# Full-width column sums for softmax and RMS-norm, and a rotary step moved one head later

### Which function is being tuned?

```python
xn = layernorm(x)                                  # x: [8, 2048, 2048], one [2048, 2048] per core
q, k, v = heads(xn @ Wq.T), heads(xn @ Wk.T), heads(xn @ Wv.T)   # 16 q heads, 4 k/v heads, D = 128
q, k = rope(rms_norm(q), rms_norm(k))              # rms_norm: q * rsqrt(mean(q*q) + 1e-6)
bias = graph_scale * (Rq @ Rk.T)                   # 12 heads of rank 32; the first 4 symmetrised
scores = where(causal, q @ k.T / sqrt(128) + bias, -inf)
attn = softmax(scores) @ v                         # exp, divided by its sum over the keys
ffn = gelu(xn @ W0.T + bias0) @ W1.T + bias1       # 2048 -> 8192 -> 2048
out = x + attn @ Wo.T + ffn
```

### What does the change do?

The two products with a column of ones (`onescS`, 128x1) become products with a 128x128 matrix of ones (`onesmS`), which leave the sum in all 128 partitions. The steps on that sum (`f_r1`, `f_r2`, `f_r3`, `f_rd1`) then work on 128 partitions instead of one, and the cast to bf16, the product with the row of ones and the copy out of PSUM are left out, in both places. In the query projections the rest of a head's rotary step (`f_qraw` to `f_qT`) is put into a function that is called one head later, behind the next head's `f_r3` (the five steps are as before, and `f_qraw` waits for its own head's `f_r3`); the scale row has two buffers for that. Nothing is changed in the layer norm, in the k projection, in the output projection and in the feed-forward part.

```diff
+    onesmS = EC(nc.sbuf_tensor("onesmS", [128, 128], BF16))
...
                 def f_dmm(e):
-                    return e.matmul(ps[2][0:1, :], onescS[:, :],
+                    return e.matmul(ps[2][:, :], onesmS[:, :],
                                     ar[:, AM_QSQ:AM_QSQ + 512], start=True, stop=True)
...
                 def f_r1(e):
-                    e.tensor_scalar(rowf[0:1, 0:512], ps[2][0:1, :], 1.0 / 128.0,
-                                    cstS[0:1, C_EPSRMS:C_EPSRMS + 1], ALU.mult, ALU.add)
+                    e.tensor_scalar(rowf[:, 0:512], ps[2][:, :], 1.0 / 128.0,
+                                    cstS[:, C_EPSRMS:C_EPSRMS + 1], ALU.mult, ALU.add)
...
                 def f_r2(e):
-                    e.reciprocal(rowf[0:1, 512:1024], rowf[0:1, 0:512])
+                    e.reciprocal(rowf[:, 512:1024], rowf[:, 0:512])
...
-                def f_r3(e):
-                    e.activation(rowf[0:1, 0:512], rowf[0:1, 512:1024], AF.Sqrt)
+                rs_o = AM_RSBC if hh % 2 == 0 else AM_RS2
+                def f_r3(e, rs_o=rs_o):
+                    e.activation(ar[:, rs_o:rs_o + 512], rowf[:, 512:1024], AF.Sqrt)
...
-                def f_r4(e):
-                    e.tensor_copy(rbf[0:1, :], rowf[0:1, 0:512])
...
-                def f_bc(e):
-                    return e.matmul(ps[2][:, :], onesrS[:, :], rbf[0:1, :],
-                                    start=True, stop=True)
...
-                def f_rsbc(e):
-                    e.tensor_copy(ar[:, AM_RSBC:AM_RSBC + 512], ps[2][:, :])
...
+                def mk_rope(hh=hh, h=h, bank=bank, par=par, rs_o=rs_o, v_r3=v_r3):
+                    def doit():
...
+                    return doit
+                if pend_rope is not None:
+                    pend_rope()
+                pend_rope = mk_rope()
+            if pend_rope is not None:
+                pend_rope()
+                pend_rope = None
...
                             def f_den(e, tt=tt, slot=slot, nt=nt):
-                                return e.matmul(ps[2][0:1, :], onescS[:, :],
+                                return e.matmul(ps[2][:, :], onesmS[:, :],
...
                 def f_rd1(e):
-                    e.reciprocal(rowf[0:1, 0:512], ps[2][0:1, :])
+                    e.reciprocal(rowf[:, 512:1024], ps[2][:, :])
                 op("vector", f_rd1, (sPE, v_avden))
-                flush("vector")
-                def f_rd2(e):
-                    e.tensor_copy(rbf[0:1, :], rowf[0:1, 0:512])
-                op("vector", f_rd2)
-                v_rd = flush("vector")
-                def f_bc2(e):
-                    return e.matmul(ps[2][:, :], onesrS[:, :], rbf[0:1, :],
-                                    start=True, stop=True)
-                v_bc2 = pe(f_bc2, (sDV, v_rd), inc=True)
-                def f_rsbc2(e):
-                    e.tensor_copy(ar[:, AM_RSBC:AM_RSBC + 512], ps[2][:, :])
-                op("vector", f_rsbc2, (sPE, v_bc2))
                 ps2_free = (sDV, flush("vector"))
                 def f_aT(e, h=h, avb=avb):
                     e.tensor_tensor(ar[:, AT_O + h * 512:AT_O + h * 512 + 512],
-                                    avb[:, :], ar[:, AM_RSBC:AM_RSBC + 512], ALU.mult)
+                                    avb[:, :], rowf[:, 512:1024], ALU.mult)
```

More of the change, by code:

```diff
@@ L62, in build @@
     d_onesr = nc.dram_tensor("onesr", [1, 128], BF16, kind="ExternalInput").ap()
+    d_onesm = nc.dram_tensor("onesm", [128, 128], BF16, kind="ExternalInput").ap()
     d_y1sp = nc.dram_tensor("y1sp", [E, S], BF16, kind="Internal").ap()
@@ L76, in build @@
     AM_O = PB_O + 4 * 512
-    TB_O = AM_O + 8 * 512
+    TB_O = AM_O + 9 * 512
     HACT_O = 0
@@ L92, in build @@
     AM_Y1 = AM_O + 6 * 512
+    AM_RS2 = AM_O + 8 * 512
     prog = {e: [] for e in ENGS}
@@ L176, in build @@
     dma("sync", onescS[:, :], d_onesc[:, :])
-    v_const = dma("sync", onesrS[:, :], d_onesr[:, :])
+    dma("sync", onesrS[:, :], d_onesr[:, :])
+    v_const = dma("sync", onesmS[:, :], d_onesm[:, :])
     def f_gshalf(e):
@@ L503, in f_r1 @@
                 def f_r1(e):
-                    e.tensor_scalar(rowf[0:1, 0:512], ps[2][0:1, :], 1.0 / 128.0,
-                                    cstS[0:1, C_EPSRMS:C_EPSRMS + 1], ALU.mult, ALU.add)
+                    e.tensor_scalar(rowf[:, 0:512], ps[2][:, :], 1.0 / 128.0,
+                                    cstS[:, C_EPSRMS:C_EPSRMS + 1], ALU.mult, ALU.add)
                 op("vector", f_r1, (sPE, v_dmm))
-                flush("vector")
+                ps2_free = (sDV, flush("vector"))
@@ L514, in build @@
                 op("scalar", f_r3, (sDV, v_r2))
                 v_r3 = flush("scalar")
-                def f_r4(e):
-                    e.tensor_copy(rbf[0:1, :], rowf[0:1, 0:512])
-                op("vector", f_r4, (sAC, v_r3))
-                v_r4 = flush("vector")
-                def f_bc(e):
-                    return e.matmul(ps[2][:, :], onesrS[:, :], rbf[0:1, :],
-                                    start=True, stop=True)
-                v_bc = pe(f_bc, (sDV, v_r4), inc=True)
-                def f_rsbc(e):
-                    e.tensor_copy(ar[:, AM_RSBC:AM_RSBC + 512], ps[2][:, :])
@@ L526, in build @@
[L526 to L554, removed]
+                def mk_rope(hh=hh, h=h, bank=bank, par=par, rs_o=rs_o, v_r3=v_r3):
+                    def doit():
+                        nonlocal qps_free
+                        def f_qraw(e, bank=bank, rs_o=rs_o):
+                            e.tensor_tensor(ar[:, AM_QRAW:AM_QRAW + 512], bank[:, :],
+                                            ar[:, rs_o:rs_o + 512], ALU.mult)
+                        op("vector", f_qraw, (sAC, v_r3))
+                        v_qraw = flush("vector")
+                        qps_free[par] = (sDV, v_qraw)
+                        def f_rot(e):
+                            return e.matmul(ps[3][:, :], rotmS[:, :],
+                                            ar[:, AM_QRAW:AM_QRAW + 512],
+                                            start=True, stop=True)
+                        v_rot = pe(f_rot, (sDV, v_qraw), inc=True)
+                        def f_t1(e):
+                            e.tensor_tensor(ar[:, AM_T1:AM_T1 + 512],
+                                            ar[:, AM_QRAW:AM_QRAW + 512],
+                                            ar[:, TB_O:TB_O + 512], ALU.mult)
+                        op("vector", f_t1)
+                        flush("vector")
+                        def f_t2(e):
+                            e.tensor_tensor(ar[:, AM_QRAW:AM_QRAW + 512], ps[3][:, :],
+                                            ar[:, TB_O + 512:TB_O + 1024], ALU.mult)
+                        op("vector", f_t2, (sPE, v_rot))
+                        flush("vector")
+                        def f_qT(e, hh=hh):
+                            e.tensor_tensor(ar[:, QT_O + hh * 512:QT_O + hh * 512 + 512],
+                                            ar[:, AM_T1:AM_T1 + 512],
+                                            ar[:, AM_QRAW:AM_QRAW + 512], ALU.add)
+                        op("vector", f_qT, qT_free[hh])
+                        qT_free[hh] = (sDV, flush("vector"))
+                    return doit
@@ L887, in _host_inputs @@
     base["onesr"] = np.ones((1, 128), BFD)
+    base["onesm"] = np.ones((128, 128), BFD)
     return base
```

### Where does the old version spend its time?

How to read it: one execution, slowest core, us unless ns; L and a number is a source line. 1 busy time by engine, 2 the same in 40 slices (tenths; PEclk the granted TensorE clock), 3 DMA queues, 4 the chain that set the end, 5 groups by cost and what they waited for, 6 DMA issues and landing times.

```text
span 6619.3 us, 43697 instructions; the slowest of 8 cores (6579.7 to 6619.3 us)
## 1 busy us (share of the span) xinstructions
PE 4325.8 (65%) x14256; PEld 1415.5 (21%) x14256; DVE 1533.9 (23%) x1997; ACT 818.6 (12%) x1201; POOL 185.3 (3%) x292
## 2 busy tenths in 40 slices
PE   1347544455646566456576567897798779878976
PEld 1112111021111211111111111342233234323332
DVE  6541244514344222323312232000000000000000
ACT  1000010101112111112021113210011001001100
POOL 0000000010000000000000000000000000000000
PEclk9767556576565755657755556998899889989988
DMA  2102313251314222225122211343344334334433
GB/s 91 51 26 66 103 64 108 86 175 41 108 51 154 84 73 99 82 86 177 59 70 91 84 45 48 127 141 124 123 134 132 124 122 143 128 123 134 141 126 118
DMA packets 176318, 672.20 MB, mean 102 GB/s; under 512 B 21858, under 2 KB 30178, under 8 KB 152034
## 3 DMA queue, kind: packets, MB, share of 16 engines
q1 hardware_dynamic: 126434, 426.12, 20.1%
q10 hardware_dynamic: 18432, 134.23, 6.1%
q0 software_dynamic: 31232, 109.07, 4.2%
HBM read 560.28 MB, written 109.05 MB: 101 GB/s over the span
## 4 chain that ended last, share of the span: by engine, by line
PE 50%; DMA 28%; DVE 15%; issue 4%; ACT 2%; DVEq 1%; ACTq 0%; SPq 0%; POOLq 0%; POOL 0%
PE ps L739 12%; DMA wcbb<-wbf 11%; PE ps L766 7%; PE ps L486 5%; PE ps L581 5%; PE ps L629 4%; PE ps L636 4%; PE ps L592 4%; DMA xtb<-xT 3%; DVE rowf L509 3%; DMA wbf<-wcbb 3%; PE ps L289 3%; DMA wcbf<-w 3%; DVE rowf L651 3%; DMA wcbf<-wv 2%
## 5 line engine op out<-in xcount | busy, mean ns | idle before, releaser
L766 PE MATMUL ps<-ar,wcbb 128*128 128x512 bf16 x4096 | 1034.1, 416 | 372.3 <-DMA wcbb<-wbf 367.9
L739 PE MATMUL ps<-xnT,wcbb 128*128 128x512 bf16 x4096 | 916.9, 381 | 65.1 <-DMA wcbb<-wbf 47.1
L766 PEld LDWEIGHTS ps<-ar,wcbb 128*128 128x128 bf16 x4096 | 418.4, 105 | 988.0 <-issue 622.1
L581 PE MATMUL ps<-ar 128*128 128x512 bf16 x640 | 366.6, 578 | 394.0 <-DVEq L127 360.1
L610 ACT ACTIVATE ar<-ps,cstS 128x512 bf16<-128x512 f32 x640 | 439.7, 687 | 1445.7 <-PE ps L592 814.0
L783 DVE SCALAR_TENSOR_TENSOR fst<-ps,b1S,ar 128x512 f32<-128x512 f32 x64 | 48.0, 751 | 2350.2 <-DMA ar<-y1sp 2350.2
L739 PEld LDWEIGHTS ps<-xnT,wcbb 128*128 128x128 bf16 x4096 | 388.4, 98 | 593.6 <-issue 168.5
L486 PE MATMUL ps<-xnT,wcbb 128*128 128x512 bf16 x1024 | 358.9, 527 | 126.3 <-DMA wcbb<-wbf 67.7
L747 ACT ACTIVATE ar<-ps,b0S 128x512 bf16<-128x512 f32 x256 | 176.0, 687 | 1857.8 <-PE ps L739 1857.8
L629 PE MATMUL ps<-ar 128*128 128x512 bf16 x640 | 364.9, 570 | 11.5 <-DVEq L127 9.9
L636 PE MATMUL ps<-ar,onescS 128*1 128x512 bf16 x640 | 350.4, 547 | 0.0
(11 more groups left out here) (83 smaller groups left out, 2004.3 us busy)
## 6 DMA issues: line engine op xcount, KB each, us to landing
wcbb<-wbf SPq DMA_DIRECT2D x608, 512.0 KB
wcbf<-w ACTq DMA_DIRECT2D x128, 1024.0 KB, 5.3
wbf<-wcbb POOLq DMA_DIRECT2D x160, 512.0 KB, 3.3
wcbf<-x SPq DMA_DIRECT2D x16, 1024.0 KB
wcbf<-wv SPq DMA_DIRECT2D x64, 256.0 KB
wcbf<-wq SPq DMA_DIRECT2D x16, 1024.0 KB
wcbf<-wo SPq DMA_DIRECT2D x16, 1024.0 KB
xtb<-xT SPq DMA_DIRECT2D x64, 256.0 KB
```

What stands on the lines that cost most here:

```text
L581: return e.matmul(bank[:, :], ar[:, KT_O + g * S + tt * 128: KT_O + g * S + (tt + 1) * 128], ar[:, QT_O + hh * 512:QT_O + hh * 512 + 512], ...
L739: return e.matmul(bank[:, :], wcbb[:, slot * 2048 + ec * 128: slot * 2048 + (ec + 1) * 128], xnT[:, ec * S + sc * 512: ec * S + sc * 512 + ...
L766: return e.matmul(bank[:, :], wcbb[:, slot * 2048 + i * 128: slot * 2048 + (i + 1) * 128], ar[:, HACT_O + ncb * 512:HACT_O + (ncb + 1) * 512],
```

### What were the times without the change?

| what | value |
|---|---|
| time, median of 3 runs | 6742.72 us (6727.31 to 6816.23) |
| profiled execution: its own time, span | 6621.06 us, 6619.3 us |
| TensorE busy | 4325.8 us (65%), 14256 products |
| VectorE busy | 1533.9 us (23%) |
| ScalarE busy | 818.6 us (12%) |
| chain that ended last, by engine | PE 50%, DMA 28%, DVE 15%, ACT 2% |
| chain, largest lines | PE L739 12%, DMA wcbb<-wbf 11%, PE L766 7%, PE L486 5% |
| chain, the two reciprocals | DVE L509 3%, DVE L651 3% |

### What happened to the run time?

Change in run time: -6.9%.

| what | before | after |
|---|---|---|
| time, median of 10 runs | 6739.92 us (6620.57 to 6816.23) | 6303.78 us (6159.08 to 6392.18) |
| ratio of the undisturbed runs | 1 | 0.9315 (95% interval 0.9244 to 0.9386) |
| span of core 5 in the profiled execution | 6619.3 us | 6151.9 us |
| mean granted TensorE clock of core 5 | 0.736 | 0.770 |

The kernel became 6.85% faster by this ratio; 4.8% had been forecast. In some executions, the profiled one of the changed kernel among them, four of the eight cores (there 0 to 3) ran at a lower granted clock than the other four; the ratio leaves such executions out, and the rows are read from core 5, as those of before are.

What follows compares the result with a forecast made beforehand. Where the change acts, TensorE was taken to be bounded by short VectorE chains it waits for in program order. 6743 - 205 (query projections) - 128 (attention) + 10 (weight loads) = 6420 us, range 6320 to 6550 us.

Steps and rivals of the forecast that it cites:

- TensorE's busy time stays nearly as it is, with some 10 us for the wider weight loads at a guess: Whole kernel: TensorE's busy time was to stay nearly unchanged, with about 10 us added for wider weight loads.
- The gain between the heads: Attention, between heads: without cast, product and copy the final multiplication starts 2.1 us earlier; 128 us less over 64 heads.
- the whole boundary moves forward: Attention: weight casts and the next head's scaled bias rows stand behind the multiplication, so each boundary moves about 2 us.
- The query projections: Rotary step behind the next head's reciprocal: 8.5 us plus 6 x 2.85 us, 25.6 us per half, 205 us over 8.
- The growth of the reciprocals, the strongest way to end slower: Reciprocals on 128 partitions grow from 3.34 to 5.6 us (290 us), attention gives nothing: 6843 us; slower by over 2%: 0.03.

### Why was the prediction too cautious?

The forecast was 323 us less (6743 to 6420 us); between the fastest runs it became 462 us (6620.57 to 6159.08 us). The main cause of what it missed is the width of the product that sums the exponentials. This one edit, made alone in the kernel before, takes 210 us out of the attention and gives a ratio of 0.970 (0.9625 to 0.9774); taken back alone in the changed kernel, it puts 178 us back (attention 1778 to 1956 us).

- **Failed step: "TensorE's busy time stays nearly as it is, with some 10 us for the wider weight loads at a guess".** The sign was wrong: in the attention the busy time fell by 270 us (1307 to 1037 us). With one column of weights the load starts only 0.54 us after the start of the product before it, and the 128-column load behind it 0.51 us after the sum's start; with 128 columns both run beneath the product before them, and a key tile (128 keys of one head) takes 2.35 instead of 2.56 us at the same clock. The heads 0 to 3, which stay at 1.2 GHz (granted clock 0.50) in both kernels, lose 30 us by this over 160 tiles (414 to 384 us), 0.19 us per tile. The Trainium skill, "TensorE: Matmul & The Clock Gate", section "Weight-path perf modes — Fast Weight Load (FWL) and DoubleRow", says that the fast load is on for 128 weights that aren't FP32. The trace fits for the length of the load: 64 columns loaded in 0.13 us, 128 columns in 0.11 us. What hides a load is not shown by that, since the 128-column load behind the one-column product was not hidden.
- **The granted clock was left out of the sum.** Before, the heads 4 to 11 ran at 0.50 (1.2 GHz) although the profile shows TensorE without gaps (a load that is not hidden does not show as one): the head numbered 5 of the fourth chunk was busy for 34.07 of 34.18 us. With the wide product it took 25.29 us at 0.68, part of it at 2.4 GHz. The heads 4 to 11 lost 161 us in all (690 to 529 us). If their 320 tiles lost the same 0.19 us by spacing, that is 61 us, and about 100 us are the clock's; this split is an estimate. It fits a head of the second chunk that stayed at 0.50 in the changed kernel: its eight tiles took 15.68 instead of 17.16 us, 0.19 us less per tile. The Trainium skill, same page, section "What's actually happening", says that the clock is throttled by default and that activity releases the throttle. The rows before differ: work without gaps stayed at 1.2 GHz in these heads, and the clock rose with the wide product.
- **The gain between the heads was right in mechanism and too large in size.** Forecast were 128 us: the chain behind the sum (reciprocal, cast, product with the row of ones, copy) gets shorter by 2.1 us, and each of the 64 boundaries between heads was to move forward by about 2 us. With the narrow sum kept, the shorter chain gave 94 us (2050 to 1956 us); on top of the wide sum it gave only 63 us (1840 to 1778 us). The step that did not hold is "the whole boundary moves forward". A head with bias rows waits for the casts of the feed-forward weights that stand behind the chain. In the first chunk, with one cast per boundary (ten such boundaries in each chunk), the time from the reciprocal's start to the next head's first product fell from 8.5 to 6.4 us on average, the full 2.1 us. In the second chunk, with two casts, it rose from 10.4 to 11.2 us, and in the third and fourth, with up to three, it fell by 0.9 us (16.9 to 16.0 us). The rows on the weight casts show what they waited for instead.

The group of the casts among VectorE's lines, with mean ns and the idle time before them by releaser, in the kernel before:

```profile
L436 DVE CAST wcbb<-wcbf 128x2048 bf16<-128x2048 f32 x128 | 157.1, 1228 | 200.7 <-DMA wbf<-wcbb 131.1 <-DMA wcbf<-w 53.6 <-issue 16.0
```

and in the changed kernel:

```profile
L441 DVE CAST wcbb<-wcbf 128x2048 bf16<-128x2048 f32 x128 | 157.1, 1227 | 280.2 <-DMA wcbf<-w 203.9 <-DMA wbf<-wcbb 64.2 <-issue 12.1
```

The wait for loads from memory (wcbf<-w) grew from 54 to 204 us, the wait for stores (wbf<-wcbb) fell from 131 to 64 us, and together with the rest the casts waited 80 us longer. With the wide sum alone the wait for loads was 84 us, with the shorter chain and the narrow sum 139 us. The loads are issued only behind a head's last exponential, so neither a shorter chain nor a faster head brings them forward against the head's own end.

- **The query projections were right.** Forecast were 205 us from a rotary step that runs behind the next head's reciprocal; measured were 187 us, and 189 us with this part alone, where the attention takes what it took (2049 against 2050 us). The multiplication starts right behind the next reciprocal, as reckoned. The forecast of 25.6 us per half came out as 23.3 (187 over 8).
- **The growth of the reciprocals, the strongest way to end slower, did not happen.** On 128 partitions they take 3353 and 3358 ns, on one 3341 and 3346 ns. (The 6843 us of that case come out as 6838 us from its own terms, 6743 - 205 + 10 + 290.)

With the measured terms in place of the forecast ones the sum is 6743 - 187 - 94 - 178 = 6284 us, against a measured median of 6304 us; 94 us (the chain) and 178 us (the width) are together what the attention lost.

### What carries over to other kernels?

A product with one or 64 output columns was not cheaper here than one with 128: where such a product stands between full-width products, compare the start of its weight load with the start of the product before it, and try it at full width, above all if the broad result also saves a spread afterwards. When a stage shows the granted clock at 0.50 while TensorE has no gaps, look at the shape of its products too: here the width of one product moved the clock, and shorter waits between the heads did not. And after speeding up the work between two transfers, look again at what the transfers are waiting for: here a part of the gain between the heads turned into waits for loads.

### What did the runs show of the hardware that was not expected?

- Work on TensorE that the profile shows without gaps for 34 to 41 us did not lift the granted clock from 0.50. Making one of the four products per tile 128 instead of 1 column wide lifted it in the heads 4 to 11 (head 5 of the fourth chunk: 0.68 in the changed kernel, 0.80 with this edit alone), though hardly in the first chunk (0.50 to 0.54). With 64 columns it stayed at 0.50, and so it did at 128 columns in the heads 0 to 3, with one more product of 32 rows per tile and the same closer spacing of the sum.
- A load of 64 columns took 0.13 us and was not hidden; a load of 128 columns took 0.11 us and was hidden behind a product of 128 rows and 128 columns, but not behind the one-column product (it started 0.51 us after it). The Trainium skill, "TensorE: Matmul & The Clock Gate", section "The mechanism", says in its list of what overlaps that a weight load does so with products in flight only when its row group differs. The measurement does not agree: the load at 3020.68 and the product at 3020.67 both used all 128 rows, and overlapped. The measurement decides.
- It stays open whether the clock rose because of the width itself or because of the closer spacing that comes with it.
